# Attention with split-precision projections: projections moved off the PV slots, x loaded one batch ahead, small SBUF operations moved off VectorE

**Trace summary.** One profiled execution on the slowest core, in us unless ns is written; L12 is line 12 of the kernel. 1 busy time (PEld: TensorE's weight loads), 2 busy tenths in 40 slices (PEclk: granted clock), 3 DMA queues, 4 the chain that ended last, 5 costly groups with the idle time before them and its releaser, 6 DMA issues. The chain is left out here.

```text
span 3619.1 us, 52499 instructions
## 1 busy us (share of the span) xinstructions
PE 3398.7 (94%) x17104; PEld 2474.4 (68%) x17104; DVE 2076.4 (57%) x4290; ACT 1639.7 (45%) x3493; POOL 2078.8 (57%) x1451
## 2 busy tenths in 40 slices
PE   5899999899999999999976999999999999999998
PEld 4666666666666666666644777777777777777776
DVE  3777777777777777677734434444443444444443
ACT  3676677666777767777731222222222222222221
POOL 2776677676776776777623444455454445554443
PEclk9999999999999999999977999999999999999999
DMA  5777787777877777777741011011111001111100
GB/s 164 241 243 234 241 252 231 228 243 238 252 232 242 240 244 242 242 242 246 239 155 47 36 38 36 15 41 41 41 36 38 36 16 40 41 41 39 35 9 18
DMA packets 288490, 500.87 MB, mean 138 GB/s; under 512 B 43344, under 2 KB 51536, under 8 KB 287728
## 3 DMA queue, kind: packets, MB, share of 16 engines
q1 hardware_dynamic: 288240, 497.60, 43.9%
HBM read 346.39 MB, written 50.40 MB: 110 GB/s over the span
## 5 line engine op out<-in xcount | busy, mean ns | idle before, releaser
L637 POOL TENSOR_TENSOR biasm<-biasm,maskb 128x1024 f32<-128x1024 f32 x512 | 1091.9, 2145 | 496.1 <-DMA biasm<-in_fside_Bx16xSxS_dram 493.7
L1337 POOL TENSOR_TENSOR g_lo<-g,g_hi 128x512 fp32r<-128x512 f32 x256 | 334.1, 1305 | 768.9 <-ACT g_hi L1308 768.9
L1373 DVE SCALAR_TENSOR_TENSOR gate<-ps_h,b_all,gate 128x512 f32<-128x512 f32 x256 | 191.9, 750 | 667.8 <-ACT gate L1298 667.8
L1308 ACT ACTIVATE g_hi<-g 128x512 fp32r<-128x512 f32 x256 | 161.7, 632 | 840.4 <-PE ps_out L1280 444.1
L741 PE MATMUL ps_score<-k_rows,q_rows 96*128 96x512 f32 x1024 | 501.1, 489 | 3.0 <-DVE negmax L885 2.3
L754 PE MATMUL ps_probT<-ident,prob_first 128*128 128x128 f32 x2048 | 406.3, 280 | 89.1 <-DVE probT L473 84.3
L885 DVE CUSTOM_DVE_ANT_0 prob_first<-ps_score,biasm 128x512 f32<-128x512 f32 x512 | 346.4, 687 | 223.4 <-PE ps_score L741 158.2
L885 DVE CUSTOM_DVE_ANT_0 prob_last<-ps_score,biasm 128x512 f32<-128x512 f32 x512 | 350.6, 685 | 185.1 <-PE ps_score L741 142.3
L788 ACT ACTIVATE prob_first<-prob_first,negmax 128x512 f32<-128x512 f32 x512 | 367.3, 719 | 191.0 <-DVE negmax L885 190.7
L788 ACT ACTIVATE prob_last<-prob_last,negmax 128x512 f32<-128x512 f32 x512 | 369.4, 722 | 168.8 <-DVE negmax L885 168.6
L754 PEld LDWEIGHTS ps_probT<-ident,prob_first 128*128 128x128 f32 x2048 | 279.0, 143 | 242.0 <-DVE probT L473 132.9
(11 more groups left out here) (143 smaller groups left out, 5947.0 us busy)
## 6 DMA issues: line engine op xcount, KB each, us to landing
biasm<-in_fside_Bx16xSxS_dram SPq DMA_DIRECT2D x512, 512.0 KB, 4.8
k_rows<-k_hi SPq DMA_DIRECT2D x512, 64.0 KB, 3.5
q_rows<-q_hi SPq DMA_DIRECT2D x512, 64.0 KB, 2.7
xn<-in_x_dram SPq DMA_DIRECT2D x16, 1024.0 KB, 6.5
normal_rows<-xn SPq DMA_DIRECT2D x16, 1024.0 KB, 5.5
k_rows<-k_lo SPq DMA_DIRECT2D x256, 64.0 KB, 3.5
q_rows<-q_lo SPq DMA_DIRECT2D x256, 64.0 KB, 3.1
context_t<-rsumT SPq DMA_DIRECT2D x64, 256.0 KB, 5.9
```

The source lines that it names most:

```text
L637: pool.tensor_tensor(tile, tile, maskb[:, 2 * half:2 * half + 2, :], ALU.add).then_inc(masked.sem, 1)
L1337: pool.tensor_tensor(GLO[:, f % 2, :], g[:, :], GHI[:, f % 2, :].bitcast(F32), ALU.subtract)\
L1373: dve.scalar_tensor_tensor(gate[:, :], ps_h[:, f % 2, :], b1_all[:, f:f + 1], gate[:, :], ALU.add, ALU.mult).then_inc(gate_done.sem, 1)
```

**Timings so far.**

| | before |
|---|---|
| median of 3 runs | 3614.22 us (3609.24 to 3616.51) |
| profiled execution, its own time | 3620.94 us |
| span in the trace | 3619.1 us |
| granted clock of TensorE, mean | 0.976 |
| PE busy | 3398.7 us (94%) |
| DVE busy | 2076.4 us (57%) |
| ACT busy | 1639.7 us (45%) |
| POOL busy | 2078.8 us (57%) |

**Reference program.**

```python
emb = silu(_sin_emb(timestep)) @ W_ada + b_ada
scale, shift = split(emb[:, None, :], 2, axis=-1)
x = _ln(src) * (1.0 + scale) + shift
q, k, v = (x @ Wq + bq), (x @ Wk + bk), (x @ Wv + bv)      # each to 16 heads
scores = einsum('bhqd,bhkd->bhqk', q / sqrt(32), k) + attention_bias
scores = where(src_mask, -inf, scores)
ctx = einsum('bhqk,bhkd->bhqd', softmax(scores, axis=-1), v)
x = x + (ctx @ Wo + bo)
h = _ln(x) * g2 + beta2
out = rotate(x + (_gelu2(h @ W1 + b1) @ W2 + b2), theta, phi)
```

**Change tried.**

- Projections: none in the first four slots of every 16. k and q of the third group of heads and two tiles of v take 3 slots each (4 matmuls a slot) from slot 4 on, k and q of the fourth group 5 slots each. The transposes of x run in slots 31, 33, 34 and 35 instead of 28, 30, 31 and 32. The copies out of ps_fill have slots of their own (HI_AT for ScalarE, OUT_AT for VectorE).
- x is loaded at slot 36 for the batch after the next, its statistics are taken in slots 43 to 62 of the batch before, and GpSimd normalizes it from half tile 8 on instead of 14.
- The affine copy xf of x moves from ScalarE to VectorE, the broadcast copy rsum_wide from VectorE to ScalarE, the addition of epsilon from VectorE to GpSimd. The negated mean and the copy of the modulation (mod_now) are gone: the operations read mean_var and mod.
- The bias has a ring of five half tiles of two tiles each, instead of four. V has 5 tiles instead of 6. Half of xf lies in the raw mask's buffer, and the mask is loaded at slot 44.
- TensorE waits for the low part of x chunk by chunk.

```diff
-    xf = sb("xf", [P, 2, S])
+    xf = [sb("xf", [P, S]), mask_raw[:, :, :].rearrange("p t k -> p (t k)").bitcast(F32)]
...
-    VR = 6
+    VR = 5
...
-    biasm = sb("biasm", [P, 2, NT, S])
+    BR = 5
+    biasm = sb("biasm", [P, BR, 2, S])
...
-    STACK_K, STACK_Q = (10, 26, 42, 58), (12, 30, 44, 62)
-
-
-    spread = [(0, 4, [("k", 2)]),
-              (4, 4, [("q", 2)]),
-              (8, 4, [("v", 2)]),
-              (12, 4, [("v", 3)]),
-              (20, 4, [("k", 3)]),
-              (24, 4, [("q", 3)]),
-              (28, 1, [("x", 0)]), (30, 1, [("x", 1)]), (31, 1, [("x", 2)]), (32, 1, [("x", 3)]),
+    STACK_K, STACK_Q = (10, 28, 42, 58), (12, 32, 46, 62)
+
+
+    spread = [(4, 3, [("k", 2)]),
+              (7, 3, [("q", 2)]),
+              (10, 3, [("v", 2)]),
+              (13, 3, [("v", 3)]),
+              (20, 5, [("k", 3)]),
+              (25, 5, [("q", 3)]),
+              (31, 1, [("x", 0)]), (33, 1, [("x", 1)]), (34, 1, [("x", 2)]), (35, 1, [("x", 3)]),
               (36, 4, [("k", 4)]),
               (40, 4, [("q", 4)]),
               (44, 4, [("v", 4)]),
@@ -409,8 +407,15 @@
     assert len(order) % 2 == 0 and len(qk_order) == 2 * NG
 
 
-    NORM_AT, SPLIT_AT = (14, 15, 16, 17), {20: (0,), 21: (1, 2), 22: (3,)}
-    STATS_AT, AGGR_AT, PICK_AT = (9, 10, 11, 12), 13, 27
+    HI_AT = {("k", 2): 7, ("q", 2): 9, ("k", 3): 25, ("q", 3): 30, ("k", 4): 39, ("q", 4): 43, ("k", 5): 55, ("q", 5): 59}
+    OUT_AT = {("x", 0): 32, ("x", 1): 34, ("x", 2): 35, ("x", 3): 36, ("k", 2): 9, ("q", 2): 11, ("v", 2): 13, ("v", 3): 16, ("k", 3): 27, ("q", 3): 31,
+              ("k", 4): 41, ("q", 4): 45, ("v", 4): 48, ("k", 5): 57, ("q", 5): 61, ("v", 5): 65}
+
+
+    NORM_AT, SPLIT_AT = (8, 9, 10, 11), {21: (0,), 22: (1, 2), 23: (3,)}
+
+    STORE_AT, LOAD_AT, MASK_AT = 24, 36, 44
+    STATS_AT, AGGR_AT = (43, 47, 50, 59), 62
...
+    def bias_place(b, u):
+
+        k = TL // 2 * b + u
+        return k % BR, k // BR + 1
...
+                    slot = NT * j + i
                     t = score_tile(mode, b, j, i)
                     if t is not None and t[2] % 2 == 1:
 
-                        u = 2 * t[1] + t[2] // 2 + 4
+                        u = 2 * t[1] + t[2] // 2 + BR
                         nb, nu = (t[0], u) if u < 2 * H else (t[0] + 1, u - 2 * H)
-                        if not (mode == LAST and u >= 2 * H):
+                        if nb < B:
                             maxed.wait(sp, t[0], NT * t[1] + t[2])
                             load_bias(nb, nu)
                     for f, h, r in stack_at.get(NT * j + i, []):
@@ -564,15 +579,17 @@
                     for f, h, r in stack_at.get(H * NT + NT * j + i, []):
                         if mode in WHOLE:
                             stack_rows(b - 1, mode == FIRST, f, h, r)
-                    if ("x", 0) in completed_at(mode, j, i):
+                    if slot == STORE_AT and mode in AHEAD:
                         normed.wait(sp, b, NT - 1)
                         sp.dma_start(normal_dram[bass.ds(b + 1, 1), :, :].rearrange("o (t p) d -> p (o t) d", p=P),
                                      xn[:, :, :]).then_inc(normal_out.sem, 16)
-                    if (j, i) == (1, 0) and mode in (FIRST, MIDDLE):
-                        xt_done.wait(sp, b - 1, NC - 1)
-                        normal_out.wait(sp, b - 1, 0)
-                        load_x(sp, b + 1)
+                    if slot == LOAD_AT and b + 2 < B:
+                        xt_done.wait(sp, b, NC - 1)
+                        normal_out.wait(sp, b, 0)
+                        load_x(sp, b + 2)
+                    if slot == MASK_AT and mode in AHEAD:
                         mask_ready.wait(sp, b, 0)
+                        xl_done.wait(sp, b, NC - 1)
                         load_mask(sp, b + 1)
...
+            def spread_of(b):
+                stats_done.wait(pool, b, NT - 1)
+                pool.tensor_scalar(var_eps[:, :], mean_var[:, :, 1], EPS, None, ALU.add).then_inc(eps_added.sem, 1)
+                eps_added.wait(pool, b, 0)
+                pool.tensor_tensor(rstd[:, :], var_eps[:, :], half_pow[:, :], ALU.pow).then_inc(pow_done.sem, 1)
+
             def norm(b, t):
                 if t == 0:
                     pow_done.wait(pool, b, 0)
-                    negated.wait(pool, b, 0)
-                    pool.sem_inc(pool_waited, 1)
-                pool.tensor_scalar(xn[:, t, :], xn[:, t, :], neg_mean[:, t:t + 1], rstd[:, t:t + 1], ALU.add, ALU.mult)\
+                pool.tensor_scalar(xn[:, t, :], xn[:, t, :], mean_var[:, t, 0:1], rstd[:, t:t + 1], ALU.subtract, ALU.mult)\
                     .then_inc(normed.sem, 1)
 
             def split_x(b, c):
                 xf_done.wait(pool, b, c)
-                pool.tensor_tensor(XL[:, c, :], xf[:, c % 2, :], XH[:, c, :].bitcast(F32), ALU.subtract)\
+                pool.tensor_tensor(XL[:, c, :], xf[c % 2][:, :], XH[:, c, :].bitcast(F32), ALU.subtract)\
                     .then_inc(xl_done.sem, 1)
 
             def body(mode, b):
                 if mode == START:
                     masked.credit(pool, TL // 2)
                     mask_ready.credit(pool, 1)
-                    stats_done.wait(pool, -1, 0)
-                    pool.tensor_tensor(rstd[:, :], var_eps[:, :], half_pow[:, :], ALU.pow).then_inc(pow_done.sem, 1)
+                    spread_of(-1)
                     for t in range(NT):
                         norm(-1, t)
                     for c in range(NC):
@@ -623,17 +643,16 @@
                     mask_ready.wait(pool, b, 0)
                     for u in range(TL // 2):
                         if u == NORM_AT[0] - 1 and mode != LAST:
-                            stats_done.wait(pool, b, 0)
-                            pool.tensor_tensor(rstd[:, :], var_eps[:, :], half_pow[:, :], ALU.pow).then_inc(pow_done.sem, 1)
+                            spread_of(b)
                         if u in NORM_AT and mode != LAST:
                             norm(b, NORM_AT.index(u))
                         for c in SPLIT_AT.get(u, ()):
                             if mode != LAST:
                                 split_x(b, c)
                         j, half = u // 2, u % 2
-                        s = u % 4
-                        bias_in[s].wait(pool, b, u // 4)
-                        tile = biasm[:, j % 2, 2 * half:2 * half + 2, :]
+                        s, loads = bias_place(b, u)
+                        pool.wait_ge(bias_in[s], 16 * loads)
+                        tile = biasm[:, s, :, :]
                         pool.tensor_tensor(tile, tile, maskb[:, 2 * half:2 * half + 2, :], ALU.add).then_inc(masked.sem, 1)
...
-                    if f == ("k", NG) and unit == 0:
-                        xl_done.wait(pe, b, NC - 1)
-                        xh_done.wait(pe, b, NC - 1)
+                    if f == ("k", NG) and part == 0:
+                        xl_done.wait(pe, b, c)
                     left, right = (WH, WL, WH)[part][q][:, c, cols], (XH, XH, XL)[part][:, c, :]
...
+                    before = group_before(mode, b, g)
+                    if (h, i) == (0, 2) and before is not None:
+                        rsum_done.wait(act, b, g)
+                        rt_done.wait(act, b - 1 if g == 0 else b, NG - 1 if g == 0 else g - 1)
+                        act.activation(rsum_wide[:, :, :, :],
+                                       sums[:, before[1] % 2, :, :].unsqueeze(3).broadcast_to([P, NT, GH, HD]), ACT.Copy)\
+                            .then_inc(wide_done.sem, 1)
...
-                    for f in completed_at(mode, j, i):
-                        kind, n = f
-                        ps = ps_fill[:, order.index(f) % 2, :]
-                        if kind == "x":
+                    if mode != END:
+                        for kind, n in [f for f in completed_at(mode, j, i) if f[0] == "x"]:
                             xt_done.wait(act, b, n)
-                            if n == 0:
-                                mod_done.wait(act, b, 0)
-
-                            if n >= 2:
-                                xl_done.wait(act, b, n - 2)
-                                xh_done.wait(act, b, n - 2)
-                            elif mode != START:
-                                xl_done.wait(act, b - 1, n + 2)
-                                xh_done.wait(act, b - 1, n + 2)
                             if n == 0 and mode != START:
 
                                 proj_done.wait(act, b, NG - 1)
                                 vproj_done.wait(act, b, 1)
-                            for o, done in ((XH[:, n, :], xh_done), (xf[:, n % 2, :], xf_done)):
-                                act.activation(o, ps, ACT.Identity, bias=mod_now[:, 1, n:n + 1],
-                                               scale=mod_now[:, 0, n:n + 1]).then_inc(done.sem, 1)
-                        elif kind in "qk":
```

(129 more changed lines are left out.)

5 lines of the change are left out of this document (1 added, 4 removed).

**Outcome.** Run time went down by 3.7%.

The changed kernel takes 3482.57 us (median of 4 runs, 3478.31 to 3482.87) against 3615.36 us; the ratio is 0.9632, with a 95% interval of 0.9615 to 0.9649, so 133 us or 3.7% are gained. The prediction had 3550 us with a lower bound of 3495 us: the direction was right, the gain twice what was forecast.

What follows compares the result with a forecast made beforehand. The prediction took TensorE to bound the attention stage; 3.0 + 1.4 + 1.1 us less about 1.4 us of new waits gave 4.1 us a batch, 66 us over 16 batches. It forecast 3550 us, between 3495 and 3604 us.

Steps and rivals of the forecast that it cites:

- TensorE bounds the stage, and only its idle time and its clock can be gained.: Attention stage: TensorE busy 419.49 of 450 us; gain only from 7.5 us idle and about 2.2 us of clock a batch.
- Half of the transpose wait goes, 3.0 us a batch.: TensorE's wait for VectorE to empty the transpose bank, 5.9 us a batch: half was expected to go, 3.0 us.
- The clock gives back 1.1 us a batch.: TensorE's granted clock of 0.98 loses about 2.2 us a batch; about half, 1.1 us, was expected back.
- Both fill waits of x's transposes go, 1.4 us.: TensorE's waits for normalized x (0.85 us a batch) and q's low part (0.7): nearly all expected to go, 1.4 us.
- About 1.4 us a batch of new waits.: About 1.4 us lost: x split later on GpSimd, x copies queued on VectorE, four matmuls sharing a slot in places.
- VectorE loses about 6 us a batch of small operations: VectorE sheds modulation copy (2.08 us), negated mean (1.43) and four wide copies (2.4), taking over x copies priced at 2.7 us.
- the projections leave the PV slots: Attention stage: the number of matmuls stays as it was, so gain comes only from TensorE's idle time and clock.

**Why the gain was twice the forecast.**

The main cause of the 133 us is two parts of the change together: x loaded and measured a batch ahead, and the fifth half tile of bias. A kernel with these two and nearly everything else as before took 3489.91 us, ratio 0.9661 (0.9636 to 0.9685), 122 of the 133 us. (What made room for the fifth half tile stayed in it: V's ring of five and its last copy at slot 65, half of xf in the mask's buffer, the mask loaded at slot 44; so did the addition of epsilon on GpSimd and TensorE's wait for x chunk by chunk.) Added alone to the kernel before, x's timing made it 0.4% slower.

The parts overlap, so their prices do not add up. With x's timing and the new slot plan, but four half tiles and the small operations as before, the kernel took 3547.54 us: 69 us gained. So the slot plan can stand in for part of what the fifth half tile does; with the fifth half tile in place, going back to the old slot plan costs 9 us only. From the changed kernel, going back to four half tiles costs 40 us (92 us of gain stay), and putting x's timing back costs 80 us (53 us stay). Part of those 80 us is new: VectorE then waited 3.7 us a batch for x, against 1.0 us in the kernel before.

How they work together, as the traces read: TensorE waits for the transpose banks when VectorE is later than the two banks cover, and VectorE, which takes its instructions in order, is late by the sum of all that held it up shortly before. Before, that was a wait for x's transfer and four statistics at slots 9 to 13, waits of 1.5, 1.1 and 1.4 us for bias masked just in time at slots 24, 26 and 58, and small copies of up to 2 us. Taking away one part leaves another over the limit: without the copy of the modulation alone, the 1.94 us wait of slot 29 went and two other waits grew (3602 us, ratio 0.9984, within noise); with x's timing alone, the waits of slots 11 to 15 went and one of 2.3 us appeared in slot 63. With the two largest parts gone, the small ones stay covered. How late VectorE may be before TensorE waits was not measured.

Point by point:

- "TensorE bounds the stage, and only its idle time and its clock can be gained." Right. Over 15 batches, idle time fell by 77.9 us and the clock's loss by 35.8 us, of 128.6 us in all. By the prediction's own figures, 7.5 us idle and 2.2 us of clock a batch, up to 155 us could be gained; its lower bound of 3495 us allowed 119 us, and no reason was given for stopping there.
- "Half of the transpose wait goes, 3.0 us a batch." Mis-sized, and the largest miss: in the four batches that the prediction read it fell from 5.8 to 0.9 us a batch, so 4.8 us went, and over 13 batches from 5.2 to 0.8 us. The prediction priced only the work that leaves VectorE, and never looked at why VectorE was late when its work had room: it was busy for 329 of 450 us.
- "The clock gives back 1.1 us a batch." Mis-sized: 2.4 us. The low clock, 1.2 GHz instead of 2.4, was granted 15 times in the 15 batches before, 14 of them during or just behind a TensorE wait of 1.8 us or more, and once in the changed kernel. The loss follows the long waits and not the idle time in total: the kernel without the copy of the modulation had as much idle time as before, 108.1 us, but lost 11.9 us instead of 37.5; the changed kernel with x's timing put back had 74.9 us idle, in waits of up to 5.5 us, and lost 32.4 us. Kernels with 60.4, 49.4 and 44.8 us idle lost 20.5, 5.1 and 0 us.
- "Both fill waits of x's transposes go, 1.4 us." Right, and a third of 0.3 us a batch, for xf, went with them, 1.8 us in all.
- "About 1.4 us a batch of new waits." The new wait was 0.85 us a batch, on xf ahead of the first k projection, where the prediction had put it.
- "VectorE loses about 6 us a batch of small operations", given as the chief reason. Wrong as a cause: with the negated mean and the copy of the modulation put back the kernel took 3485.42 us, 7 us by the ratio. With those two, the wide copies and xf all back where they were, and the slot plan of before too, 122 us of gain remained. In both kernels the copy of the modulation took about 1 us on average and not 2.08, so its old price is not tested. With four half tiles these operations and copies matter more: x's timing and the slot plan gained 92 us with them moved and 69 us with them back.
- Neither the bias ring nor VectorE's own wait for x was priced, and this is where the term for the transpose wait failed. SyncE issues each load in order behind the stacking of q and k rows, in the kernel before 3.2 to 5.1 us after the place in the ring was free (half tiles for slots 22, 24 and 26), the transfer then took 4.3 to 6.1 us and the masking 2.15 us, and VectorE's maximum began 0.2 to 0.4 us after it (means of 13 batches in the trace). With x's timing and the fifth half tile, the loads for slots 24 and 26 were still issued 5.0 and 5.2 us after their place was free, but VectorE's maximum began 2.8 and 1.1 us after the masking had ended. The waits of the kernel before showed it only as 17 us of "issue" in the same 450 us (us in total, times, longest us):

```profile
DVE prob_first L885 <- issue: 9.5, 8, 1.6
...
DVE prob_last L885 <- issue: 7.5, 8, 2.2
```

- That the projections leave the PV slots was rightly given no gain of its own: with the first four put back, slots 0 to 3 took 2.8 us more and slots 4 to 15 took 3.1 us less a batch.

By the terms as measured in those four batches the sum is 4.8 + 1.8 - 0.85 + 2.4 = 8.2 us a batch; by the means of 15 batches idle time and clock gave 5.2 + 2.4 = 7.6 us, 121 us for 16 batches, and the rest of the 133 us is not placed. What stays open: the ring of five without x's timing was not run on the kernel before, so it isn't known how much it would give alone, nor what the parts that made room for it gave.

**What to carry to other kernels.**

When an engine with a queue in order feeds the bottleneck through a few buffers, cut the steady state into its slots and write down, for each, how late that engine is and what made it late; the bottleneck waits only for the sum over the buffers' cover, so single cures can measure as nothing, and two together as most of the gain, and more than one pair can do it. Never put an operation that waits for a transfer just ahead of copies that others need. And where long waits are followed by a lower clock, price the clock's loss by the long waits and not by the idle time in total.

**What the runs showed of the hardware.**

Two small VectorE operations between SBUF tiles, the negated mean and the copy of the modulation, ended when GpSimd's running instruction ended. In the kernel before, all 29 of them that began while GpSimd was busy ended within 0.04 us of the end of a GpSimd instruction, and the 3 that began with GpSimd idle took 0.17 us. VectorE's statistics, 0.69 us, did not wait so. The negated mean of 4 elements in the kernel before, and GpSimd's four additions of the mask, of 2.11 us each, in the same stretch:

```profile
993.97 1.74 DVE L843 TENSOR_SCALAR neg_mean<-mean_var 128x4 f32<-128x4 f32 x1
995.62 0.16 DVE L844 TENSOR_SCALAR var_eps<-mean_var 128x4 f32<-128x4 f32 x1
```

```profile
989.33 8.44 POOL L637 TENSOR_TENSOR biasm<-biasm,maskb 128x1024 f32<-128x1024 f32 x4 [4.56 <-DMA biasm<-in_fside_Bx16xSxS_dram]
```

989.33 + 3 x 2.11 = 995.66, and the operation on VectorE ran from 993.97 to 995.71; the one after it, as small, took 0.16 us. The copy of the modulation ended at 1019.97 beside an addition that ran from 1017.82 to about 1019.93. The Trainium skill, page "SBUF — State Buffer", section "SBUF: two separate sides", calls the port pair that VectorE and GpSimd share "an exclusive lock, not a bandwidth split"; the rows of these two operations agree.

GpSimd's normalization became slower, though it does the same arithmetic. The changed kernel subtracts the mean as it stands in mean_var:

```profile
L620 POOL TENSOR_SCALAR xn<-xn,mean_var,rstd 128x512 f32<-128x512 f32 x16 | 33.3, 2080 | 0.0
```

and with the negated mean put back, which is added, it is:

```profile
L626 POOL TENSOR_SCALAR xn<-xn,neg_mean,rstd 128x512 f32<-128x512 f32 x16 | 12.4, 774 | 0.0
```

That is 2080 against 774 ns each, 5 us a batch on GpSimd. What this cost the kernel was not measured by itself. Which of the two, the subtraction or the scalar operand's place, makes the difference was not tried apart.
